# Graph attention layer on one core: look-ahead of three groups, r spread from its columns, last two steps by halves

### What does this kernel compute?

```python
# x: 8192 x 256 float32, adj: 8192 x 8192 int32 (0 or 1), W: 256 x 256, a: 512 x 1
h = relu((x - mean(x)) / sqrt(var(x) + 1e-5))        # by row
g = h @ W
s1, s2 = g @ a[:256, 0], g @ a[256:, 0]
e = leaky_relu(s1[:, None] + s2[None, :], 0.01)
att = softmax(where(adj > 0, e, -9e15), axis=1)
out = x + g + att @ h
```

### What was edited?

Seven edits. TensorE turns the identity matrix 30 times into a bank that nobody reads, before its first real work. The load of the second group of x no longer waits for the first. VectorE takes statistics three groups ahead in place of four, scales two in place of three, and its first two groups are written out in an order of their own; ScalarE and TensorE have their first groups in another order too. TensorE spreads r straight from its columns, with 128 partitions, ahead of `last_h(1, 1)`, where it spread the turned copy after it. VectorE masks both halves of the first step before it copies r, and `take_last_h(1)` comes after the mask of the second step. In the last block the last two steps run by pairs of banks: banks 0 and 2 are finished and turned back while banks 1 and 3 still have a step to go. The result of the last block is stored in four parts of two tiles in place of two parts of four.

```diff
 TINY = 1e-30
+WARM_UP = 30
 WEIGHT_SCALE = 2.0 ** -21
...
                     .then_inc(weights_loaded, 16)
+            load_x(1, 1)
             sp.wait_ge(x_loaded[0], 16)
-            for s in range(1, XS):
+            for s in range(2, XS):
                 load_x(s, s)
...
-            for half in range(2):
-                tiles = slice(half * TB // 2, (half + 1) * TB // 2)
-                sp.wait_ge(scaled_too, (half + 1) * 3)
-                sp.wait_ge(tail_added, half + 1)
+            def store_tail(first_tile):
+                tiles = slice(first_tile, first_tile + 2)
                 sp.dma_start(out_t[:, (NB - 1) * TB + tiles.start:(NB - 1) * TB + tiles.stop, :],
...
-            sp.wait_ge(tail_stored, 32)
+            for part in range(2):
+                sp.wait_ge(scaled_too, part * 3 + 2)
+                store_tail(part * TB // 2 + 2)
+                sp.wait_ge(scaled_too, part * 3 + 3)
+                sp.wait_ge(tail_added, part + 1)
+                store_tail(part * TB // 2)
+
+            sp.wait_ge(tail_stored, 64)
             sp.wait_ge(second_pass_ready, 1)
...
                 copy_turned(g, 1, ahead == 0)
-                if ahead >= 3:
-                    root(g + 3, s + 3)
+                if ahead >= 2:
+                    root(g + 2, s + 2)
                 if ahead >= 1:
...
             copy_turned(0, 0)
+            copy_turned(0, 1)
             root(1, 1)
-            copy_turned(0, 1)
+            high_node(0, 0)
             nodes(1, 1, False)
-            high_node(0, 0)
             root(2, 2)
+            copy_turned(1, 0)
+            copy_turned(1, 1)
+            nodes(2, 2, False)
+            high_node(1, 1)
             root(3, 3)
-            high_node(1, 1)
-            for s in range(1, XS):
-                group(s, s, free=(s + 1 >= XS))
+            copy_turned(2, 0)
+            nodes(3, 3, False)
+            copy_turned(2, 1)
+            high_node(2, 2)
+            root(4, 4)
+            high_node(3, 3)
+            group(3, 3)
             with act.Fori(1, NI - 1) as i:
...
             act.wait_ge(acc_stored, 16 + STORED * (NB - 1))
-            for n, bank in enumerate((0, 1)):
-                act.wait_ge(acc_ready, (NB - 1) * (NACC - 1) + 1 + 2 * n)
+            for part, bank in enumerate((0, 1)):
+                act.wait_ge(acc_ready, (NB - 1) * (NACC - 1) + 1 + 2 * part)
                 nc.scalar.activation(bank_in_acc(bank), bank_by_tiles(bank), ACT.Copy).then_inc(acc_free, 1)
-            act.wait_ge(denom_ready, 2 * NB)
-            for part in range(2):
-                act.wait_ge(out_turned, part + 1)
+                if part == 0:
+                    act.wait_ge(denom_ready, 2 * NB)
+                act.wait_ge(out_turned, 2 * part + 1)
                 nc.scalar.activation(scaled_tail[:, part, :], psum[:, W0 + 2 * part, 0:F], ACT.Copy,
...
             statistics_and_variance(2, 2)
-            statistics_and_variance(3, 3)
-            scales(2, 2)
-
-            def group(g, s, stored=None, loaded=None, ahead=4):
+
+            def group(g, s, stored=None, loaded=None, ahead=3):
...
                 take_h(g, s, 0, stored)
-                if ahead >= 4:
-                    dve.wait_ge(x_loaded[s], loaded)
+                if ahead >= 3:
+                    dve.wait_ge(x_loaded[(s + 3) % XS], loaded)
                     for k in range(G):
-                        last = statistics(g + 4, k)
+                        last = statistics(g + 3, k)
                         if k == G - 1:
                             last.then_inc(stats_done, 1)
-                        scale_step(g + 3, (s + 3) % XS, k)
-                    scale_step(g + 3, (s + 3) % XS, G)
-                    variance(g + 4, s)
-                elif ahead == 3:
-                    scales(g + 3, (s + 3) % XS)
+                        scale_step(g + 2, (s + 2) % XS, k)
+                    scale_step(g + 2, (s + 2) % XS, G)
+                    variance(g + 3, (s + 3) % XS)
+                elif ahead == 2:
+                    scales(g + 2, (s + 2) % XS)
                 take_h(g, s, 1)
...
-            for s in range(XS):
+            take_h(0, 0, 0)
+            scales(2, 2)
+            take_h(0, 0, 1)
+            statistics_and_variance(3, 3)
+            take_h(1, 1, 0)
+            scales(3, 3)
+            dve.wait_ge(x_loaded[0], 32)
+            for k in range(G):
+                last = statistics(XS, k)
+            last.then_inc(stats_done, 1)
+            variance(XS, 0)
+            take_h(1, 1, 1)
+            for s in range(2, XS):
                 group(s, s, loaded=32)
...
                 for s in range(XS):
-                    group(i * XS + s, s, 16 * i, 16 * (i + 2))
+                    group(i * XS + s, s, 16 * i, 16 * (i + 1 + (s > 0)))
             for s in range(XS - 1):
-                group((NI - 1) * XS + s, s, 16 * (NI - 1), ahead=XS - 1 - s)
+                group((NI - 1) * XS + s, s, 16 * (NI - 1), 16 * NI, ahead=XS - 1 - s)
             dve.wait_ge(last_s_ready, 1)
...
-
+                for half in range(IH):
+                    columns = slice(half * 512, (half + 1) * 512)
                     nc.vector.tensor_copy(r_buf[:, 0, columns], psum[:, S0 + half, :]).then_inc(r_copied, 1)
-                take_last_h(1)
...
                         masked(n, k, k, 16 * (b * Q + 1))
+                    if first and k == 1:
+                        take_last_h(1)
                     if k > 0:
...
             dve.wait_ge(acc_stored, 16 + STORED * (NB - 1))
-            for n, bank in enumerate((2, 3)):
-                if n == 0:
+            for part, bank in enumerate((2, 3)):
+                if part == 0:
                     dve.wait_ge(acc_ready, (NB - 1) * (NACC - 1) + 2)
...
                 nc.vector.tensor_copy(bank_in_acc(bank), bank_by_tiles(bank)).then_inc(tail_drained, 1)
-            dve.wait_ge(tail_loaded, 16)
-            for part in range(2):
-                dve.wait_ge(out_turned, part + 1)
+                dve.wait_ge(tail_loaded, 16)
+                dve.wait_ge(out_turned, 2 * part + 2)
                 for n in (2, 3, 1):
...
             pe.wait_ge(ident_ready, 2)
+            for n in range(WARM_UP):
+                nc.tensor.transpose(psum[:, 3, 0:P], ident[:, :], ident[:, :])
...
-            turn_pair(0, 0, 0)
-            pe.wait_ge(wx_ready, KF * 2)
-            with pe.Fori(0, NI - 1) as i:
-                for s in range(XS):
-                    turn_pair(i * XS + s, s, 1)
-                    product(i * XS + s, 0)
-                    turn_pair(i * XS + s + 1, (s + 1) % XS, 0)
-                    product(i * XS + s, 1)
-            for s in range(XS - 1):
-                g = (NI - 1) * XS + s
+            def group(g, s):
                 turn_pair(g, s, 1)
                 product(g, 0)
-                turn_pair(g + 1, s + 1, 0)
+                turn_pair(g + 1, (s + 1) % XS, 0)
                 product(g, 1)
+
+            turn_pair(0, 0, 0)
+            turn_pair(0, 0, 1)
+            pe.wait_ge(wx_ready, KF * 2)
+            product(0, 0)
+            product(0, 1)
+            turn_pair(1, 1, 0)
+            for s in range(1, XS):
+                group(s, s)
+            with pe.Fori(1, NI - 1) as i:
+                for s in range(XS):
+                    group(i * XS + s, s)
+            for s in range(XS - 1):
+                group((NI - 1) * XS + s, s)
             turn_pair(NG - 1, XS - 1, 1)
...
             nc.tensor.transpose(psum[0:T, 0, 0:P], r_cols, ident[:, :]).then_inc(r_ready, 1)
-            last_h(1, 1)
-
-            pe.wait_ge(r_turned_ready, 1)
             pe.wait_ge(h_used, 2 + (NG - 1) * PG)
...
                 last = nc.tensor.matmul(psum[:, S0 + it // 4, (it % 4) * P:(it % 4 + 1) * P],
-                                        ident[0:T, it:it + 1].to_broadcast([T, P]), r_turned, start=True, stop=True)
+                                        r_cols[:, it:it + 1].to_broadcast([P, P]), ident[:, :], start=True, stop=True)
                 if it % 4 == 3:
                     last.then_inc(r_ready, 1)
+            last_h(1, 1)
+            pe.wait_ge(r_turned_ready, 1)
             for k in range(PG, G):
...
-            def turn_out(part, bank):
+            def turn_half(part, kf, bank):
...
                 for n in range(TB // 2):
-                    it = part * TB // 2 + n
-                    for kf in range(KF):
-                        to = natural(psum[:, bank + n // 2, n % 2 * F:(n % 2 + 1) * F])[:, :, kf, :]
-                        mm = nc.tensor.transpose(to, turned_acc[:, it, kf, :], ident[:, :])
-                mm.then_inc(out_turned, 1)
+                    to = natural(psum[:, bank + n // 2, n % 2 * F:(n % 2 + 1) * F])[:, :, kf, :]
+                    mm = nc.tensor.transpose(to, turned_acc[:, part * TB // 2 + n, kf, :], ident[:, :])
+                    if kf == KF - 1 and n % 2 == 1:
+                        mm.then_inc(out_turned, 1)
...
```

(24 more changed lines are left out.)

### What did one profiled run look like?

How to read it: one execution, slowest core, us unless ns; L and a number is a source line. 1 busy time by engine, 2 the same in 40 slices (tenths; PEclk the granted TensorE clock), 3 DMA queues, 4 the chain that set the end, 5 groups by cost and what they waited for, 6 DMA issues and landing times.

```text
span 1496.4 us, 25753 instructions
## 1 busy us (share of the span) xinstructions
PE 1476.9 (99%) x6603; PEld 1223.2 (82%) x6603; DVE 1413.8 (94%) x1950; ACT 1363.3 (91%) x1899; POOL 1308.7 (87%) x568
## 2 busy tenths in 40 slices
PE   6999999999999999999999999999999999999998
PEld 5878888888888888888888888888888888888886
DVE  7879999999999999999999999999999999999996
ACT  7989988899889998899988998899998999889984
POOL 2569988899989999899998999889998999989995
PEclk9999999999999999999999999999999999999999
DMA  9377666555855577555765568555775557655682
GB/s 322 121 261 254 242 244 246 204 202 198 214 193 196 198 208 210 194 201 205 198 207 201 196 201 219 184 197 203 202 212 200 200 200 203 208 179 197 203 218 85
DMA packets 119549, 307.83 MB, mean 206 GB/s; under 512 B 34112, under 2 KB 52800, under 8 KB 119376
## 3 DMA queue, kind: packets, MB, share of 16 engines
q1 hardware_dynamic: 90352, 299.91, 57.5%
q0 software_dynamic: 29152, 7.37, 5.8%
HBM read 290.46 MB, written 25.20 MB: 211 GB/s over the span
## 4 chain that ended last, share of the span: by engine, by line
PE 97%; DVE 1%; DMA 1%; ACT 0%; POOL 0%; issue 0%; DVEq 0%; ACTq 0%
PE psum L1102 31%; PE psum L1096 31%; PE psum L1098 31%; PE psum L1029 3%; PE psum L1019 1%; DMA x_sb<-x 1%; DVE stats L647 0%; PE psum L1051 0%; DVE ring L920 0%; POOL p_lo L413 0%; ACT psum L534 0%; DVE ring L783 0%; DVE ring L702 0%; DVE r_buf L787 0%; PE psum L1078 0%
## 5 line engine op out<-in xcount | busy, mean ns | idle before, releaser
L413 POOL TENSOR_TENSOR p_lo<-ring,p_hi 128x1024 fp32r<-128x1024 f32 x512 | 1246.6, 2488 | 123.3 <-ACT p_hi L556 114.0
L1096 PE MATMUL psum<-p_hi,node_hi 128*128 128x512 f32 x2048 | 797.9, 390 | 0.4 <-ACT p_hi L556 0.4
L1098 PE MATMUL psum<-p_hi,node_lo 128*128 128x512 f32 x2048 | 796.8, 389 | 0.0
L534 ACT ACTIVATE psum<-r_buf,neg_f,f 128x512 f32<-128x512 f32 x1022 | 753.9, 768 | 36.9 <-DVE ring L797 36.8
L797 DVE SCALAR_TENSOR_TENSOR ring<-psum,f,ring 128x512 f32<-128x512 f32 x1022 | 719.9, 747 | 47.4 <-ACT psum L534 35.2
L814 DVE TENSOR_TENSOR psum<-psum,ring 128x1024 f32<-128x1024 f32 x504 | 616.9, 1224 | 0.1
L556 ACT ACTIVATE p_hi<-ring 128x1024 fp32r<-128x1024 f32 x511 | 539.4, 1055 | 63.3 <-PE psum L1102 61.2
L1102 PE MATMUL psum<-p_lo,node_hi 128*128 128x512 f32 x2048 | 551.6, 389 | 1.6 <-POOL p_lo L413 1.6
L1102 PEld LDWEIGHTS psum<-p_lo,node_hi 128*128 128x128 f32 x2048 | 384.3, 188 | 82.1 <-POOL p_lo L413 2.4
L1096 PEld LDWEIGHTS psum<-p_hi,node_hi 128*128 128x128 f32 x2048 | 384.4, 188 | 81.6 <-ACT p_hi L556 0.9
L1098 PEld LDWEIGHTS psum<-p_hi,node_lo 128*128 128x128 f32 x2048 | 384.6, 188 | 79.3
(11 more groups left out here) (93 smaller groups left out, 209.5 us busy)
## 6 DMA issues: line engine op xcount, KB each, us to landing
ring<-adj_t SPq DMA_DIRECT2D x256, 1024.0 KB, 4.7
out<-ring SPq DMA_DIRECT2D x18, 512.0 KB, 3.0
x_sb<-x SPq DMA_DIRECT2D x16, 512.0 KB, 5.7
out<-acc POOLq DMA_DIRECT2D x28, 256.0 KB, 4.5
r_buf<-r_rows SPq DMA_DIRECT2D x7, 512.0 KB, 5.4
ring<-x_plus_hw SPq DMA_DIRECT2D x1, 1024.0 KB, 5.3
r_buf<-a SPq DMA_DIRECT2D x1, 256.0 KB, 4.0
wx<-w SPq DMA_DIRECT2D x4, 64.0 KB, 3.4
```

Of the source, the lines that this page charges most:

```text
L413: nc.gpsimd.tensor_tensor(p_lo[:, k % LS, :], ring_f[:, k, :], p_hi[:, k % HS, :].bitcast(F32), ALU.subtract).then_inc(p_lo_ready, 1)
L534: nc.scalar.activation(psum[:, W0 + half, :], r_buf[:, row, half * 512:(half + 1) * 512], ACT.Relu, bias=neg_f1[:, bass.ts(jt, 1)], scale= ...
L1096: nc.tensor.matmul(psum[:, bank, :], node_hi[:, jt, features(bank)], p_hi[:, jt % HS, columns(bank)], start=(jt == 0), stop=False)
L1098: nc.tensor.matmul(psum[:, bank, :], node_lo[:, jt, features(bank)], p_hi[:, jt % HS, columns(bank)], start=False, stop=False)
```

### What were the times without the change?

| | us |
|---|---|
| median of 3 runs | 1498.94 (1497.83 to 1499.54) |
| the profiled execution's own time | 1498.11 |
| its span | 1496.4 |
| PE busy | 1476.9 (99%) |
| VectorE (DVE) busy | 1413.8 (94%) |
| ScalarE (ACT) busy | 1363.3 (91%) |
| GpSimd (POOL) busy | 1308.7 (87%) |
| from 50 to 60 us: PE, ScalarE, VectorE busy | 10.00, 9.82, 9.31 of 10 |

### Did it help?

Change in run time: +0.33%.

The changed kernel takes 1503.55 us (median of 7 runs, 1502.88 to 1504.91) against 1498.94 us before: slower, ratio 1.0033, 95% interval 1.0024 to 1.0043. The forecast was 1496.4 us, and the time lies above its range. The profiled execution took 1504.71 us, its span is 1503.0 us. So the two spans are 6.6 us apart, where the medians are 4.6 apart.

What follows compares the result with a forecast made beforehand. The prediction took TensorE, busy 99% of the span, as the bound, with main-stage steps unchanged. Start minus 1.8, passage plus 0.5 and end minus 1.2 us summed to minus 2.5 us: 1496.4 us, range 1494.6 to 1498.3.

Steps and rivals of the forecast that it cites:

- TensorE's steady pace in the first stage: First stage: TensorE runs at 2.18 us a pair from the fourth product on; old durations were kept in the new order.
- a lead of about 3 us at the fourth product: Start: fourth product near 19 us instead of 22.28; ScalarE cannot catch up, so about 1.8 us lasts: minus 1.8 us.
- The passage: Passage to the main stage, at 86 us: h waits behind the spread of r, first mask near 88.6, not 87.94: plus 0.5 us.
- The end: Last 8 us: last scaling still ends near 1491.9 us, but half the stored bytes have gone before: minus 1.2 us.
- The strongest way to slower: Passage costs 1.5 us more because `take_last_h(1)` delays the second step's sums, start gains nothing: 1499.5 us; slower by over 0.2%: 0.04.

### Why was the prediction wrong?

The main cause of the slowdown is the look-ahead of three groups in the first stage, as VectorE's order has it: in a group VectorE first takes h (reads TensorE's product out of PSUM and adds it to x), which waits for TensorE's product and once for a store, and only then computes the scales that ScalarE needs for its very next group. With a look-ahead of four those scales were wanted a group later. Put into the kernel before alone, this look-ahead cost 4.3 us (1502.71 against 1498.42, ratio 1.0031, interval 1.0018 to 1.0043). With the scales moved ahead of the first take of h in every group from the third on, and nothing else altered, the changed kernel went from 1503.55 to 1498.51 us, from 4.6 us above the kernel before to 0.1 above it.

Step by step:

- **TensorE's steady pace in the first stage was taken to stay at 2.18 us a product.** This is the step that failed. The forecast replayed the first few groups in the new order and then let the old pace carry the lead on. It gave the shorter look-ahead no price. The steady part became a ring over three engines: product, take of h, statistics with scales, node, copy, next product. It took 9.74 us for two groups instead of 8.73. From 44 us to the end of the stage this cost 4.0 us in the profiled execution (lag 2.6 us there, 6.6 at the end), and with the look-ahead of three alone in the kernel before 3.9 us came after 40 us. The ring can be added up from pieces whose lengths the change left nearly as they were: product, turn and product 4.2 us, take of h 0.9, scales 1.7, node 2.1 and copy 0.5 make 9.4 us, and hand-overs between the engines the rest; TensorE's own share is only 8.73.
- **Of a lead of about 3 us at the fourth product, 1.8 us should last, as ScalarE cannot catch up.** The lead was 4.4 us there, 1.3 at the tenth product, and none was left. Beside the ring there was a cap that the forecast had not seen: the fifth group's h goes into the first group's buffer, and its store, issued at 26.2 us among the last loads of x, had landed only at 35.1 us. VectorE, being early, waited 2.63 us for it, with the next scales behind it. From the eleventh to the thirteenth product the lead of 1.2 us turned into the lag of 2.6 us, some 1.5 us of it because the clock fell to half in the profiled execution. No run has the ring without this wait, since both the look-ahead alone (2.0 us of that wait) and the order with the scales ahead (no such wait) change the two together; but in the trace of the look-ahead alone, at full clock, the lead of 1.2 us had become a lag of 0.3 behind the wait, and the other 3.9 us came later. With the look-ahead of four brought back from the fifth group on, the new start came to 1500.19 us, and with all of VectorE's and ScalarE's old first stage to 1499.06 us (1498.42 for the kernel before beside them). With the scales ahead and the old passage the new start came to 1497.58 us, and the kernel before with only the new end took 1497.60: the new start was worth nothing net.
- **The passage was to cost 0.5 us, by h taken behind the whole spread of r.** The mechanism was right: the first mask came 0.45 us later and the second step's weights 0.44 us. (The forecast's own figures, 88.6 against 87.94 us, give 0.7 rather than 0.5.) What was priced at nothing, and named only as the way to slower, is the last pair's h, taken after the second mask: it leaves TensorE idle for 2.27 us. Behind the second step's weights, with the new end's share taken off, this adds some 0.4 us in the changed kernel and 1.0 us in the one with the scales moved ahead, where the clock fell after it. With the scales moved ahead, putting the old passage back took the time from 1498.51 to 1497.58 us, of which the two sets of runs of the kernel before leave 0.8.
- **The end was to bring 1.2 us.** The stores brought 1.06 us, from the last scaling to the end of the span 3.44 instead of 4.50. The scaling itself ended 0.3 us later relative to the steps (0.25 with the new end alone), which the forecast had as no change. The new end alone in the kernel before measured 1497.60 us against 1498.25, ratio 0.9994 (0.9985 to 1.0003): 0.65 us less, with an interval that holds no change.
- **The strongest way to slower was given as 1499.5 us, by the passage and a start that gains nothing** (its terms add up to 1499.7). The start did gain nothing, and the passage cost more than counted, though by 0.4 us and not by 1.5; but a first stage that gets slower than before was not among the ways considered, so 4% for slower was far too little.

### What carries over to other kernels?

When a pipeline's look-ahead is shortened, count the ring before anything else: add up the work from one engine's result around the other engines until it is needed again, waits included, and compare it with the pace that the busiest engine sets for as many groups as the ring spans. If the look-ahead must be short, put the work that another engine wants next ahead of the work that waits. A lead won at the start lasts only as far as the next thing that comes at a fixed time, here a store that shares the queue with the loads.

### What did the runs show of the hardware?

- The granted clock in the profile's rows fell to its lower level (1.2 GHz of 2.4) after pauses of TensorE, but not after each: in the kernel with the scales moved ahead TensorE was idle for 2.27 us until 93.83 us, the clock was 0.52 from 94 to 96 us and the matmuls of 512 columns took 0.63 us in place of 0.39; in the changed kernel the same pause, until 100.53 us, was followed by matmuls of 0.39 us. There, however, the clock was 0.50 from 42 to 44 us, after two pauses of about 1 us, and a product took 3.10 us instead of 1.91. The Trainium skill, "TensorE: Matmul & The Clock Gate", section "HAM oscillation — how this bites in real kernels", describes a gate that falls back to half rate when TensorE waits between pieces of work; the trace of the kernel with the scales moved ahead agrees.
- Before the change the rows give the granted clock as 1.00 from 9 to 14 us, while eight matmuls of 258 columns took 3.57 us there and 1.9 us later. Where the rows do give 0.50, from 18 to 24 us with VectorE's and ScalarE's old first stage, eight of them took 3.81 us. With the 30 turns of the identity sixteen took 3.73 us in the changed kernel, but 4.47 us in the kernel with the scales ahead and the old passage, with a granted clock of 0.50 from 10 to 12 us: the turns did not always bring the full clock. So the duration of a known matmul told the clock better than the granted clock did in the kernel before. The Trainium skill, "TensorE: Matmul & The Clock Gate", section "Seeing it yourself", warns that clock events in a trace can be unreliable; the row of the kernel before agrees.
- The 30 turns themselves took 6.29 us, 0.21 us each, and delayed nothing, since the first real turn waited for ScalarE until 8.96 us.
